# A chain of layer 0's query work spread over ScalarE and GpSimd in a one-core Perceiver kernel

## The chip, the cores and the metric

One core of one Trainium2 chip (trn2) runs the whole kernel as one launch. The metric is the device time of the launch in microseconds, the median over runs.

## What is computed

The reference takes a latent array `x` (4 batches x 128 rows x 128 features) through two layers. Layer 0 is cross-attention over a context of 2048 rows, then self-attention over 16 heads of the features, then a gated feed-forward block. Layer 1 is cross-attention over the same context with 16 heads of 8 and a key mask, then a self-attention block with gates, then a mixture of 8 experts. The part that matters here is the seam between the two layers:

```python
x = x + _L0_attn_ref(_layernorm(x), ...)      # "a" steps in the kernel
x = x + _L0_ffn_ref(_layernorm(x), ...)       # "f" steps
x = x + _L1_xattn_ref(_layernorm(x), ctx, ctx, mask, Wq, bq, ...)   # q = (ln(x) @ Wq + bq) / sqrt(8): "q" steps
```

## The kernel before, in words

Five engine queues (TensorE, ScalarE, VectorE, GpSimd, SyncE) are written out by hand, each as a fixed order of calls, and tied by semaphores. `at(name, b)` is the semaphore and value at which step `name` of batch `b` is done; each group of steps in `LINES` shares one semaphore, so an engine's order and the order in `LINES` agree.

**Layer 0** (`l0_*`) runs batch after batch: `i_` is the batch in cross-attention, `a_ = i_ - 1` the one in self-attention, `f_ = i_ - 2` the one in the feed-forward and query steps. Beside this it projects keys and values of layer 1 (`keys_pe`, `values_dve`, `key_rest_dve`, `key_first_act`, `key_second_act`, `key_third_pool`) and stores them to DRAM. A key is kept as the sum of three bf16 parts.

**The query steps of one batch**: `ln_norm_dve(v, "q_ln", b)` (L700), `q_turn_pe` (L460), `q_turned_act` (L621), `q_project_pe` (L465), `q_parts_dve` (L818), `x1_store_q` (L1222, SyncE stores the three parts to `q_stack`), `x1_load_q` (L1229, twelve loads spread them over the partitions). `q_parts_dve` is six VectorE instructions: add bias and scale out of PSUM into `q_f` (L822), then cast to bf16, subtract, cast, subtract, cast (L827, L830). Only batch 0's come inside layer 0; batches 1 to 3 have them in the next stage.

**Cross-attention of layer 1** (`x1_*`) has 16 units (4 batches x 4 groups of heads). A unit has 16 chunks: `rows_chunk` (L1269, a 64x128x512 bf16 product into one of three PSUM banks 4, 5, 7, the ring) and `max_chunk` (L1494, VectorE's maximum over it). After a unit's chunks VectorE reduces its maxima (L1498), GpSimd splits them into three bf16 columns (L1603 to L1610), TensorE transposes these (`turn_max_pe`, L1280) and ScalarE copies them (L1438). Then the unit's eight steps follow: `cols_chunk` (L1298), ScalarE's exponential (L1473), `values_chunk` (L1315). The maxima run 24 chunks (`AHEAD`) ahead: chunks 0 to 23 stand alone, then each step N carries two chunks. A chunk can be written once the use three places before it in the ring was read.

Chunk 0 waits for `q_in0` (batch 0's twelve query loads). The first `values_chunk` waits for `v_in0`, which SyncE loads in `l0_sync` after it has loaded batch 0's queries, the keys of units 3 and 2, and stored batch 3's keys and values.

The rest of layer 0's chains is put between the 24 chunks and the first steps, by lists in `x1_pe` (L1371), `x1_act` (L1458), `x1_dve` (L1531) and `x1_pool` (L1583): batch 1's query steps, batch 2's self-attention, feed-forward and query steps, and the first half of batch 3's self-attention. The rest of batch 3 (`LATE`) follows at the chunks of `LATE_STEPS` (L244), its query projection at chunk 70. Layer 0's attention steps use PSUM bank 2, its feed-forward and query steps bank 3; the late ones have places in the ring. `cols_chunk` writes banks 0 to 3, so its step N = 1 waits until banks 2 and 3 are read (L1289 to L1291).

On GpSimd, `a_root_pool` (L943) is a power over 32 columns.

## Time and profile before

| what | value |
|---|---|
| median of 3 runs | 449.82 us (448.47 to 457.2) |
| profiled execution, its own time | 453.36 us |
| its span, first to last instruction | 451.5 us |
| mean granted TensorE clock | 0.939 |
| TensorE busy | 380.6 us, 84% |
| VectorE busy | 317.9 us, 70% |
| ScalarE busy | 254.5 us, 56% |
| GpSimd busy | 112.9 us, 25% |

Layer 0 runs to about 110 us of the span, layer 1's cross-attention to about 330 us, the rest to the end. In the rows below an engine's name is PE (TensorE), DVE (VectorE), ACT (ScalarE), POOL (GpSimd) or SPq (SyncE's DMA queue), and Lnnn is a line of the kernel. Times are microseconds from the span's start.

### The profile page before, as it was taken

How to read it: one execution, taken by the hardware profiler on the slowest of the kernel's cores; microseconds unless marked ns; L12 is line 12 of the kernel's file. 1: busy time of each engine (PE TensorE's matmuls, PEld its weight loads, DVE VectorE, ACT ScalarE, POOL GpSimd, SP SyncE). 2: the span in 40 equal slices, each digit the busy share in tenths (PEclk: the TensorE clock that was granted, in tenths of full speed). 3: DMA queues.
4: the chain of work that ended last, by engine and by line, in shares of the span. 5: the costliest groups of instructions: out<-in, count | busy, mean ns of one | idle time of the engine just before them, and what ended most of it. 6: DMA issues, size and time to landing. Idle time of an engine off the chain costs nothing.

```text
span 451.5 us, 11646 instructions
## 1 busy us (share of the span) xinstructions
PE 380.6 (84%) x4698; PEld 253.4 (56%) x4698; DVE 317.9 (70%) x757; ACT 254.5 (56%) x423; POOL 112.9 (25%) x193
## 2 busy tenths in 40 slices
PE   1989788856669888899999999999896876999997
PEld 0666556635224444455555555555553444889996
DVE  4457454685877687999999999999568997543322
ACT  1355336153014556777777777777865585544442
POOL 3242829246150020100000000000104846321000
PEclk9999988998555698999999999999999999999999
DMA  8988492833881042245444444443323000000000
GB/s 243 362 300 242 156 281 58 298 97 86 298 181 53 22 102 74 70 98 124 116 98 108 121 113 98 102 118 94 97 76 93 1 2 2 0 1 3 12 1 12
DMA packets 31093, 49.83 MB, mean 110 GB/s; under 512 B 6480, under 2 KB 20120, under 8 KB 29144
## 3 DMA queue, kind: packets, MB, share of 16 engines
q1 hardware_dynamic: 30480, 48.84, 38.1%
q8 instruction: 37, 0.61, 0.6%
q10 hardware_dynamic: 432, 0.20, 0.5%
q0 software_dynamic: 128, 0.06, 0.1%
q14 instruction: 16, 0.13, 0.1%
HBM read 36.97 MB, written 12.12 MB: 109 GB/s over the span
## 4 chain that ended last, share of the span: by engine, by line
PE 48%; DVE 31%; ACT 8%; issue 7%; POOL 3%; DMA 2%; SPq 0%; DVEq 0%; ACTq 0%; POOLq 0%
DVE tC L1494 19%; PE ps L1315 7%; PE ps L2396 6%; PE ps L2379 6%; PE ps L1269 5%; ACT arena L1473 3%; PE ps L1298 3%; PE ps L363 3%; PE ps L403 3%; PE ps L375 2%; PE ps L379 2%; DMA arena<-in_ctx_t 2%; DVE arena L709 2%; DVE arena L734 1%; ACT arena L1438 1%
## 5 line engine op out<-in xcount | busy, mean ns | idle before, releaser
L1494 DVE TENSOR_REDUCE tC<-ps 128x1 f32<-128x512 f32 x256 | 161.2, 684 | 27.4 <-PE ps L1269 27.1
L1473 ACT ACTIVATE arena<-ps 128x1024 f32<-128x1024 f32 x128 | 129.7, 1024 | 39.6 <-PE ps L1298 36.7
L1315 PE MATMUL ps<-arena 128*9 128x128 f32 x2048 | 82.9, 281 | 6.6 <-ACT arena L1473 6.1
L1269 PE MATMUL ps<-arena 64*128 64x512 bf16 x256 | 67.6, 418 | 2.7 <-DVE tC L1494 2.6
L1298 PE MATMUL ps<-arena 64*128 64x128 bf16 x1024 | 58.1, 223 | 0.3 <-DVE arena L822 0.3
L1315 PEld LDWEIGHTS ps<-arena 128*9 128x9 f32 x2048 | 43.9, 91 | 24.0 <-ACT arena L1473 11.6
L1298 PEld LDWEIGHTS ps<-arena 64*128 64x128 bf16 x1024 | 41.4, 97 | 13.9 <-issue 3.0
L1269 PEld LDWEIGHTS ps<-arena 64*128 64x128 bf16 x256 | 18.0, 94 | 38.2 <-issue 21.9
L1603 POOL TENSOR_TENSOR tC<-tC 128x4 bf16<-128x4 f32 x16 | 3.4, 211 | 140.4 <-DVE tC L1498 140.4
L2429 ACT ACTIVATE arena<-ps,EC 128x256 f32<-128x256 f32 x64 | 26.0, 474 | 22.0 <-PE ps L2379 22.0
L2495 DVE SCALAR_TENSOR_TENSOR xN<-ps,small,xN 128x128 f32<-128x128 f32 x32 | 9.8, 347 | 31.2 <-PE ps L2396 31.1
L2396 PE MATMUL ps<-arena 128*128 128x128 f32 x256 | 31.3, 276 | 0.0
L2396 PEld LDWEIGHTS ps<-arena 128*128 128x128 f32 x256 | 30.7, 192 | 0.9
L2379 PE MATMUL ps<-arena 128*128 128x256 f32 x128 | 30.6, 382 | 0.0
L379 PEld LDWEIGHTS ps<-W,arena 128*128 128x128 f32 x128 | 18.1, 206 | 14.0 <-issue 7.2
L2379 PEld LDWEIGHTS ps<-arena 128*128 128x128 f32 x128 | 23.1, 190 | 3.0 <-DVE arena L2486 0.3
L959 POOL TENSOR_TENSOR arena<-arena 128x512 bf16<-128x512 f32 x16 | 18.5, 1163 | 21.7 <-ACT arena L568 21.7
L2248 POOL TENSOR_TENSOR arena<-arena 128x512 f32<-128x512 f32 x16 | 16.3, 1039 | 26.1 <-DVE arena L2148 26.1
L943 POOL TENSOR_TENSOR arena<-arena,small 128x32 f32<-128x32 f32 x4 | 21.9, 5469 | 3.3 <-DVE arena L759 3.3
L726 DVE TENSOR_TENSOR arena<-ps,R 128x512 f32<-128x512 f32 x16 | 11.0, 689 | 15.6 <-PE ps L379 15.5
L379 PE MATMUL ps<-W,arena 128*128 128x128 f32 x128 | 18.4, 290 | 3.9 <-DVE arena L726 3.9
L695 POOL TENSOR_TENSOR rstd<-var_eps,neg_half 128x1 f32<-128x1 f32 x12 | 6.6, 550 | 56.6 <-DVE var_eps L691 56.5
(276 smaller groups left out, 569.4 us busy)
## 6 DMA issues: line engine op xcount, KB each, us to landing
k_parts_d<-arena SPq DMA_DIRECT2D x4, 1536.0 KB, 7.2
arena<-k_parts_d SPq DMA_DIRECT2D x32, 192.0 KB
v_units<-arena SPq DMA_DIRECT2D x4, 1152.0 KB, 10.2
arena<-v_units SPq DMA_DIRECT2D x16, 288.0 KB, 6.6
arena<-in_ctx_t SPq DMA_DIRECT2D x8, 512.0 KB, 6.6
arena<-in_ctx SPq DMA_DIRECT2D x8, 512.0 KB, 8.9
arena<-k_parts_d SPq DMA_DIRECT2D x32, 128.0 KB
arena<-in_w SPq DMA_DIRECT2D x16, 256.0 KB, 3.7
```

The lines of the kernel that those rows point to most:

```text
L379: m = pe.matmul(bank(5, 128, 128 * (t % 4)), ctxT[b % 2][:, t * 128:(t + 1) * 128], mat("L1x_v"), start=True, stop=True)
L943: g.tensor_tensor(head_n, head_sq, half, ALU.pow).then_inc(line("a_headn"), 1)
L959: g.tensor_tensor(k_parts[b % 2][:, 2, at], k_rest[c % 2], k_parts[b % 2][:, 1, at], ALU.subtract).then_inc(sem("k3_done"), 1)
L1269: pe.matmul(bank(ring_bank("chunk", c)), q_of(n, 0)[rows, g_, :], k_slot[u][rows, g_, k_ * BANK:(k_ + 1) * BANK], start=True, stop=True).t ...
L1298: m = pe.matmul(bank((k2 % 2) * 2 + a_, 128, 256 * kk + 128 * g_), k_slot[u][rows, g_, kt * 128:kt * 128 + 128], q_of(n, 1)[rows, g_, :], ...
L1315: m = pe.matmul(ps[32 * h_:32 * h_ + PV_COLS, 6 * BANK:6 * BANK + 128], v_slot[u][:, kt * HQ * PV_COLS + h_ * PV_COLS:kt * HQ * PV_COLS + ...
L1473: act.activation(p_ring[k2 % 4], ps[:, 2 * BANK * (k2 % 2):2 * BANK * (k2 % 2) + 2 * BANK], ACT.Exp).then_inc(sem("exp1"), 1)
L1494: v.tensor_reduce(chunk_max[n % 2][:, at:at + 1], bank(ring_bank("chunk", c)), AX.X, ALU.max, negate=True).then_inc(sem("max_taken"), 1)
L2248: g.tensor_tensor(ss, ss, bc_in(neg_max2[:, 4 * (n % 8):4 * (n % 8) + 4], 128), ALU.add).then_inc(sem("c_sub"), 1)
L2379: pe.matmul(hidden_at(i_, t), w_all[:, e, 0, 128 * t:128 * t + 128], x_e[i_ % 2], start=True, stop=True).then_inc(sem("e_h"), 1)
L2396: m = pe.matmul(bank(OUT_AT[i_ % 2], 128, 128 * i2), h_e[i_ % 2][:, 256 * t + 128 * i2:256 * t + 128 * i2 + 128], w_all[:, e, 1, 128 * t:1 ...
L2429: act.activation(h_e[i_ % 2][:, 256 * t:256 * t + 256], hidden_at(i_, t), ACT.Relu, bias=EC[:, 2 * NE + e * FT + t:2 * NE + e * FT + t + 1 ...
```

## The change

1. `q_parts_dve` is split. ScalarE scales the projection out of PSUM and adds a pre-scaled bias (`q_scaled_act`, one instruction); GpSimd makes the three parts (`q_parts_pool`, five instructions). GpSimd also scales the bias (`q_bias_pool`).
2. In layer 0, `q_scaled_act` of batch 0 stands between `key_second_act(3, 0)` and `key_first_act(3, 1)`; `q_parts_pool` of batch 0 behind the root of batch 2's norm. `f_out_dve` of batch 1 leaves layer 0 and goes behind chunk 2.
3. Batch 3's norm transpose and projection use PSUM bank 0. So N = 0 waits for `a_qkn` of batch 3, N = 1 for `q_scaled` of batch 2.
4. Batch 3's self-attention steps come earlier among the 24 chunks and the query steps of batch 1 later; those of batch 2 come earlier. `f_turn_pe` waits until `q_scaled` of the batch before is done.
5. On GpSimd, the parts of batch 1 stand before the first unit's split of maxima, those of batch 2 before the second's, those of batch 3 before the fifth's.

The diff, without the lines that only carry the step lists of the semaphores and the renaming of `A_BANK`:

```diff
...
         LATE = B - 1
+
+        def in_bank(b):
+
+            return T_BANK[0] if b == LATE else A_BANK
+
         LATE_STEPS = [("a_scores", 28), ("a_mix", 33), ("a_out", 38), ("f_turn", 45), ("f_gates", 51), ("f_value", 57),
...
             pe.wait_ge(*at("f_ln_xh", b))
+            if b > 0:
+                pe.wait_ge(*at("q_scaled", b - 1))
             chain_free_pe(pe, "f_turn", b)
...
                     key_second_act(act, i_ + 1, 0)
+                    if f_ >= 0:
+                        q_scaled_act(act, f_)
                     key_first_act(act, i_ + 1, 1)
...
 
-        def q_parts_dve(v, b):
-
-            v.wait_ge(sem("in_bq"), 32)
-            v.wait_ge(*at("q1", b))
-            v.tensor_scalar(q_f, chain("q_project", b, 128, 128), bq_turned[:, :], 1.0 / math.sqrt(HD), ALU.add, ALU.mult
-                            ).then_inc(line("q_parts"), 1)
-            after(v, "q_out", 16 * len(Q_RUNS) * b)
+        def q_scaled_act(act, b):
+
+            if b == 0:
+                act.wait_ge(sem("bq_scaled"), 1)
+            else:
+                act.wait_ge(*at("q_parts", b - 1, 5))
+            act.wait_ge(*at("q1", b))
+            act.activation(q_f, chain("q_project", b, 128, 128), ACT.Identity, scale=1.0 / math.sqrt(HD), bias=bq_scaled[:, :]
+                           ).then_inc(line("q_scaled"), 1)
+
+        def q_bias_pool(g):
+
+            g.wait_ge(sem("in_bq"), 32)
+            g.tensor_scalar(bq_scaled[:, :], bq_turned[:, :], 1.0 / math.sqrt(HD), None, ALU.mult).then_inc(sem("bq_scaled"), 1)
+
+        def q_parts_pool(g, b):
+
+            g.wait_ge(*at("q_scaled", b))
+            after(g, "q_out", 16 * len(Q_RUNS) * b)
             for j in range(3):
-                v.wait_ge(*at("q_parts", b, 2 * j + 1))
-                v.tensor_copy(q_part[:, j, :], q_f).then_inc(line("q_parts"), 1)
+                if j > 0:
+                    g.wait_ge(*at("q_parts", b, 2 * j))
+                g.tensor_copy(q_part[:, j, :], q_f).then_inc(line("q_parts"), 1)
                 if j < 2:
-                    v.wait_ge(*at("q_parts", b, 2 * j + 2))
-                    v.tensor_tensor(q_f, q_f, q_part[:, j, :], ALU.subtract).then_inc(line("q_parts"), 1)
+                    g.wait_ge(*at("q_parts", b, 2 * j + 1))
+                    g.tensor_tensor(q_f, q_f, q_part[:, j, :], ALU.subtract).then_inc(line("q_parts"), 1)
 
...
                     if f_ >= 0:
-                        q_parts_dve(v, f_)
                         values_dve(v, i_ + 1, 1)
...
                 else:
-                    f_out_dve(v, f_)
                     a_scaled_dve(v, a_)
...
                     ln_root_pool(g, "a_ln", i_)
+                    if f_ >= 0:
+                        q_bias_pool(g)
+                        q_parts_pool(g, f_)
                     if a_ >= 0:
...
                 pe.wait_ge(sem("m_rows"), 2 * n + 2)
+            if N == 0:
+                pe.wait_ge(*at("a_qkn", LATE))
             if N == 1:
-                pe.wait_ge(*at("a_qkn", B - 1))
-                pe.wait_ge(*at("q_parts", B - 2, 1))
+                pe.wait_ge(*at("q_scaled", LATE - 1))
             after(pe, "exp1", N - 1)
...
                 if c == 2:
-                    q_turn_pe(pe, 1)
                     a_mix_pe(pe, 2)
                 if c == 3:
-                    q_project_pe(pe, 1)
+                    a_turn_pe(pe, 3)
                 if c == 4:
                     a_out_pe(pe, 2)
+                if c == 5:
+                    a_project_pe(pe, 3)
+                if c == 6:
+                    q_turn_pe(pe, 1)
+                if c == 7:
+                    q_project_pe(pe, 1)
                 if c == 8:
-                    a_turn_pe(pe, 3)
-                if c == 9:
                     f_turn_pe(pe, 2)
                 if c == 10:
-                    a_project_pe(pe, 3)
-                if c == 13:
                     f_gates_pe(pe, 2)
+                if c == 12:
+                    f_value_pe(pe, 2)
                 if c == 15:
-                    f_value_pe(pe, 2)
-                if c == 20:
                     q_turn_pe(pe, 2)
-                if c == 22:
+                if c == 17:
                     q_project_pe(pe, 2)
...
                 q_turned_act(act, LATE)
+            if now("q_project"):
+                q_scaled_act(act, LATE)
 
...
             a_exp_act(act, 2)
-            q_turned_act(act, 1)
             a_mix_act(act, 2)
             a_turned_act(act, 3)
+            a_squares_act(act, 3)
+            q_turned_act(act, 1)
+            q_scaled_act(act, 1)
             f_turned_act(act, 2)
-            a_squares_act(act, 3)
             f_gates_act(act, 2)
             q_turned_act(act, 2)
+            q_scaled_act(act, 2)
             act.wait_ge(sem("q_in0"), 16 * Q_DMAS)
...
                 ln_norm_dve(v, "q_ln", LATE)
-            if c == LATE_AT["q_project"] + 1:
-                q_parts_dve(v, LATE)
 
...
                     a_shift_dve(v, 2)
-                    ln_norm_dve(v, "q_ln", 1)
+                    a_sums_dve(v, 3)
                 if c == 1:
                     a_probs_dve(v, 2)
+                    a_norm_dve(v, 3)
+                if c == 2:
+                    f_out_dve(v, 1)
                 if c == 4:
-                    q_parts_dve(v, 1)
+                    ln_norm_dve(v, "q_ln", 1)
                 if c == 5:
...
                     f_sums_dve(v, 2)
-                    a_sums_dve(v, 3)
+                if c == 6:
+                    a_heads_dve(v, 3)
                 if c == 7:
-                    a_norm_dve(v, 3)
                     ln_norm_dve(v, "f_ln", 2)
-                if c == 12:
-                    a_heads_dve(v, 3)
+                if c == 9:
                     f_mix_dve(v, 2)
+                if c == 13:
+                    f_out_dve(v, 2)
+                if c == 14:
+                    ln_norm_dve(v, "q_ln", 2)
                 if c == 17:
-                    f_out_dve(v, 2)
-                if c == 19:
-                    ln_norm_dve(v, "q_ln", 2)
                     a_scaled_dve(v, 3)
-                if c == 23:
-                    q_parts_dve(v, 2)
             for N in range(ALL_STEPS):
...
 
+            ln_root_pool(g, "a_ln", 3)
             ln_root_pool(g, "q_ln", 1)
...
             ln_root_pool(g, "f_ln", 2)
-            ln_root_pool(g, "a_ln", 3)
             f_mix_pool(g, 2)
...
             out_bias_pool(g, 2)
+            q_parts_pool(g, 1)
             g.wait_ge(sem("m_zero"), 5)
             for n in range(ALL_UNITS):
+                if n == 1:
+                    q_parts_pool(g, 2)
                 if n == 2:
...
                     out_bias_pool(g, LATE)
+                if n == 4:
+                    q_parts_pool(g, LATE)
                 part = m_cols[n % 2]
...
                 g.tensor_tensor(part[:, :, 3], neg_max[n % 2], m_none, ALU.add).then_inc(sem("m_split"), 1)
```

## Rows read from the trace of the kernel before

**Rows 1.** Busy time by stage; columns: window, length, each engine's busy time (instructions), granted clock, DMA share, GB/s

```profile
110.00:139.30 29.30, 19.10 (x60) 7.89 (x60) 23.04 (x60) 3.83 (x14) 10.01 (x12) 0.50 0.74 206
139.30:157.70 18.40, 16.95 (x207) 8.72 (x208) 12.55 (x29) 9.60 (x13) 0.83 (x4) 0.59 0.12 33
...
154.00:156.00 2.00, 2.00 (x46) 1.10 (x46) 1.81 (x4) 1.48 (x3) 0.00 (x0) 0.87 0.00 0
...
205.00:312.00 107.00, 96.85 (x2007) 57.76 (x2011) 97.25 (x180) 84.47 (x104) 8.35 (x40) 1.00 0.46 111
```

**Rows 2.** Timeline, TensorE: start, length, line, operation, [idle before it <- releaser]

```profile
109.92 0.98 PE L1269 MATMUL ps<-arena 64*128 64x512 bf16 x3
...
140.03 0.61 PE L1298 MATMUL ps<-arena 64*128 64x128 bf16 x8 [0.28 <-DVE arena L822]
```

**Rows 3.** Timeline, VectorE

```profile
92.19 0.23 DVE L827 CAST arena<-arena 128x128 bf16<-128x128 f32 x1
...
105.58 0.29 DVE L810 SCALAR_TENSOR_TENSOR arena<-arena,ps 128x128 f32<-128x128 f32 x1 [3.76 <-PE ps L455]
105.90 1.20 DVE L813 SCALAR_TENSOR_TENSOR xN<-arena,xN 128x128 f32<-128x128 f32 x1
...
138.93 0.69 DVE L1494 TENSOR_REDUCE tC<-ps 128x1 f32<-128x512 f32 x1 [0.57 <-PE ps L1269]
...
187.47 0.34 DVE L822 TENSOR_SCALAR arena<-ps,bq_turned 128x128 f32<-128x128 f32 x1
...
189.24 3.67 DVE L1494 TENSOR_REDUCE tC<-ps 128x1 f32<-128x512 f32 x6
```

**Rows 4.** Timeline, SyncE's DMA queue (issue times)

```profile
92.44 1.44 SPq L1226 DMA_DIRECT2D q_stack<-arena  x3
99.64 7.62 SPq L1236 DMA_DIRECT2D arena<-q_stack  x12
...
125.33 1.77 SPq L1220 DMA_DIRECT2D arena<-v_units  x4
```

**Rows 5.** From issue to landing: all query stores (L1226), then the four value loads (L1220)

```profile
DMA to landing us min/median/max: 1.6/4.6/10.6
...
DMA to landing us min/median/max: 10.5/11.0/11.4
```

**Rows 6.** Timeline, GpSimd

```profile
54.25 0.24 POOL L1011 CAST arena<-arena 128x64 bf16<-128x64 f32 x1
...
127.30 5.50 POOL L943 TENSOR_TENSOR arena<-arena,small 128x32 f32<-128x32 f32 x1 [2.78 <-DVE arena L759]
...
135.18 0.45 POOL L954 TENSOR_TENSOR xN<-xN,R 128x128 f32<-128x128 f32 x1 [0.91 <-DVE xhN L700]
...
136.45 0.21 POOL L1610 TENSOR_TENSOR tC<-tC 128x4 bf16<-128x4 f32 x1
```

**Rows 7.** Chain that ended last, among the first chunks: start, length, what

```profile
113.56 0.54 PE ps L1269
114.09 0.72 PE ps L465 x2
...
119.99 1.19 DVE tC L1494 x2
...
121.49 0.48 PE ps L415
...
123.45 1.15 PE ps L419 x2
```

**Rows 8.** Timeline, ScalarE's copy at each unit's start (units 3 and 4, then two late ones)

```profile
188.01 0.27 ACT L1431 ACTIVATE tC<-ps 128x128 f32<-128x128 f32 x1
...
200.37 0.28 ACT L1431 ACTIVATE tC<-ps 128x128 f32<-128x128 f32 x1
...
314.23 0.28 ACT L1431 ACTIVATE tC<-ps 128x128 f32<-128x128 f32 x1
...
325.59 0.28 ACT L1431 ACTIVATE tC<-ps 128x128 f32<-128x128 f32 x1
```

More of the change, by code:

```diff
@@ L64, in build @@
             "x0_dve": [("rinv0", 1), ("x0_new", 1)],
-            "a_dve": [("a_ln_stats", 1), ("a_ln_mv", 1), ("a_ln_ve", 1), ("a_ln_xh", 1),
-                      ("a_res", 1), ("a_headsq", 1), ("a_headw", 1), ("a_headr", 1), ("a_qkn", 1), ("a_masked", 1),
+            "a_in_dve": [("a_ln_stats", 1), ("a_ln_mv", 1), ("a_ln_ve", 1), ("a_ln_xh", 1),
+                         ("a_res", 1), ("a_headsq", 1)],
+            "a_dve": [("a_headw", 1), ("a_headr", 1), ("a_qkn", 1), ("a_masked", 1),
                       ("a_nb", 1), ("a_rsum", 1), ("a_probs", 1), ("x1_new", 1)],
-            "a_pe": [("a_t", 1), ("a_qkv", 1), ("a_scores", 1), ("a_mo", 1), ("a_out", 1)],
+            "a_in_pe": [("a_t", 1), ("a_qkv", 1)],
+            "a_pe": [("a_scores", 1), ("a_mo", 1), ("a_out", 1)],
             "a_act": [("a_T", 1), ("a_sq", 1), ("a_vT", 1), ("a_exp", 1), ("a_mo_sb", 1)],
@@ L71, in build @@
             "f_dve": [("f_ln_stats", 1), ("f_ln_mv", 1), ("f_ln_ve", 1), ("f_ln_xh", 1), ("f_mix", 2), ("f_out", 1),
-                      ("x2_new", 1), ("q_ln_stats", 1), ("q_ln_mv", 1), ("q_ln_ve", 1), ("q_ln_xh", 1),
-                      ("q_parts", 6)],
+                      ("x2_new", 1), ("q_ln_stats", 1), ("q_ln_mv", 1), ("q_ln_ve", 1), ("q_ln_xh", 1)],
             "f_pe": [("f_t", 1), ("f_rk", 1), ("f_v", 1), ("q_t", 1), ("q1", 1)],
-            "f_act": [("f_T", 1), ("f_relu", 1), ("f_gate", 1), ("f_ksq", 1), ("q_T", 1)],
+            "f_act": [("f_T", 1), ("f_relu", 1), ("f_gate", 1), ("f_ksq", 1), ("q_T", 1), ("q_scaled", 1)],
+            "q_pool": [("q_parts", 5)],
             "f_pool": [("f_ln_rstd", 1), ("f_before", 2), ("q_ln_rstd", 1), ("x1_bo", 1)],
@@ L132, in build @@
         bq_turned = sb("bq_turned", [128, 1])
+        bq_scaled = sb("bq_scaled", [128, 1])
         wq_turned = sb("wq_turned", [128, 128])
@@ L414, in a_turn_pe @@
             pe.wait_ge(*at("a_ln_xh", b))
-            pe.transpose(bank(A_BANK, 128), xhN[:, b, :], ident).then_inc(line("a_t"), 1)
+            pe.transpose(bank(in_bank(b), 128), xhN[:, b, :], ident).then_inc(line("a_t"), 1)
         def a_project_pe(pe, b):
             pe.wait_ge(*at("a_T", b))
-            pe.matmul(bank(A_BANK, 256, 128), of(xhT, b), wnT[:, 0:256], start=True, stop=True)
-            pe.matmul(bank(A_BANK, 128, 384), wnT[:, 256:384], of(xhT, b), start=True, stop=True
+            pe.matmul(bank(in_bank(b), 256, 128), of(xhT, b), wnT[:, 0:256], start=True, stop=True)
+            pe.matmul(bank(in_bank(b), 128, 384), wnT[:, 256:384], of(xhT, b), start=True, stop=True
                       ).then_inc(line("a_qkv"), 1)
@@ L589, in a_turned_act @@
             act.wait_ge(*at("a_t", b))
-            act.activation(of(xhT, b), bank(A_BANK, 128), ACT.Copy).then_inc(line("a_T"), 1)
+            act.activation(of(xhT, b), bank(in_bank(b), 128), ACT.Copy).then_inc(line("a_T"), 1)
         def a_squares_act(act, b):
             act.wait_ge(*at("a_qkv", b))
-            act.activation(a_sq, bank(A_BANK, 256, 128), ACT.Square).then_inc(line("a_sq"), 1)
-            act.activation(a_vT, bank(A_BANK, 128, 384), ACT.Copy).then_inc(line("a_vT"), 1)
+            act.activation(a_sq, bank(in_bank(b), 256, 128), ACT.Square).then_inc(line("a_sq"), 1)
+            act.activation(a_vT, bank(in_bank(b), 128, 384), ACT.Copy).then_inc(line("a_vT"), 1)
         def a_exp_act(act, b):
@@ L770, in a_scaled_dve @@
             v.tensor_tensor(a_qkn.rearrange("p (g d) -> p g d", d=HD),
-                            bank(A_BANK, 256, 128).rearrange("p (g d) -> p g d", d=HD), bc_in(head_r, HD), ALU.mult
+                            bank(in_bank(b), 256, 128).rearrange("p (g d) -> p g d", d=HD), bc_in(head_r, HD), ALU.mult
                             ).then_inc(line("a_qkn"), 1)
@@ L1149, in build @@
         LATE_READ = {"a_scores": "a_masked", "a_mix": "a_mo_sb", "a_out": "x1_new", "f_turn": "f_T",
-                     "f_gates": "f_gate", "f_value": "f_out", "q_turn": "q_T", "q_project": "q_parts"}
+                     "f_gates": "f_gate", "f_value": "f_out", "q_turn": "q_T", "q_project": "q_scaled"}
         def ring_free_pe(pe, kind, i_):
@@ L1222, in x1_store_q @@
         def x1_store_q(sp, b):
-            sp.wait_ge(*at("q_parts", b, 6))
+            sp.wait_ge(*at("q_parts", b, 5))
             for (j0, j1), (c0, c1) in Q_RUNS:
```

## Prediction, made before the changed kernel was timed

> **What bounds the kernel now.** I read the busy time by stage first. From 205 to 312 us VectorE is busy 97.25 of 107 us at a granted clock of 1.00: its chunk maxima set the pace there [rows 1]. Of the change only what lies ahead of that stretch can move the end. The stretch with chunks 0 to 23 (110 to 139.3) keeps VectorE busy 23.04 of 29.3 us and TensorE 19.10, at a granted clock of 0.50, which is the 1.2 GHz level. Neither is full: the two wait for each other in turns, step by step of the chains put between the chunks. The next stretch, the first eight steps, is 18.4 us long with TensorE busy 16.95, at a mean clock of 0.59; the clock is back (0.87 in the window from 154) only near its end [rows 1]. Then the timelines: chunk 0 starts at 109.92 [rows 2], the maximum of chunk 23 at 138.93 [rows 3]. So the 24 chunks take 29.0 us, where 24 maxima at half of 1.19 us each need 14.3 [rows 7].
>
> Ahead of chunk 0, SyncE's timeline counts. VectorE's last cast of batch 0 ends at 92.42 [rows 3], the stores are issued at 92.44, the twelve loads from 99.64 to 107.26, and chunk 0 waits for the last of them [rows 4]. I bound its landing: no sooner than 107.26 plus the shortest landing of a query store, 1.6, is 108.9 [rows 5]; no later than 109.9, since chunk 0 starts then, right behind other work and with no idle time shown [rows 2].
>
> **Part 1, layer 0: VectorE's relief buys nothing, and the query gate comes later.** VectorE loses six instructions of batch 0 (the same six took 189.24 - 187.47 = 1.77 us for batch 3) and batch 1's `f_out_dve`, which waited 3.76 us for TensorE and then took 1.20 us for an instruction next to GpSimd [rows 3]. By the sum of these TensorE would be ready for chunk 0 some 2 to 3 us earlier, near 107.5. But the queries are not: ScalarE's scaling ends near 91.0 (estimate: VectorE's took its place 1.77 ahead of 92.42, at 90.65, and it lasts 0.34), and then GpSimd needs three casts and two subtractions. At 64 columns a cast took 0.24 us; the add at 128 columns took 0.45, and the four splits of 0.21 fill 135.63 to 136.66, so 0.07 to 0.08 goes between two [rows 6]. I take 0.34 for a cast of 128 columns (estimate between 0.24 and 0.45) and 0.45 for a subtraction: 3 x 0.34 + 2 x 0.45 + 4 x 0.08 = 2.25 us, so the parts are ready at 93.3, 0.85 later than before. The bounds are 5 x (0.24 + 0.08) = 1.6 (all as the cast of 64 columns) and twice 2.25, if GpSimd has to share with VectorE: 0.2 to 3.1 later. All of SyncE's list behind them shifts by as much. Chunk 0 then starts between 109.7 and 110.8; I take 110.1, +0.2 us on 109.92. `q_bias_pool` (one column, in GpSimd's idle time before the scaling is done) and batch 0's `q_scaled_act` (in ScalarE's idle time) I cost at nothing; if they stood bare they would cost 0.3 us each.
>
> **Part 2, the 24 chunks.** I laid the new order out by hand from chunk 0's start (t = 0), with the durations of the slow clock: a chunk 0.54, a pair of f32 products 0.72, the transpose of 128 rows 0.44, the projection of batch 3 1.15 + 0.43, a maximum 0.60 [rows 7], 0.04 for each hand-over, ScalarE's copies 0.28. A chunk waits for the maximum three places back, and each engine keeps its list. The stations:
> - Batch 2's probabilities are ready at t = 3.4; its `a_mix` product at 4.2, batch 3's transpose at 5.2, batch 2's `a_out` at 6.5, batch 3's projection ends at 8.6. Before, that transpose sat behind a maximum, two norms and six query instructions and began at 11.6 (121.49) [rows 7].
> - Batch 1's transpose ends at 9.6, its projection at 10.9, batch 2's at `f_turn` 11.9. Its mixes wait for GpSimd (two scalings of a 128-column tile, 1.2 us by my estimate from the add's 0.45 and the handing over) until 13.8, then the gates end at 15.0 and the value product at 16.9.
> - Batch 2's `x2_new` and sums end at 19.4 (behind the maximum of chunk 13). GpSimd's root and the norm (1.0 together) give `q_turn` at 20.4 to 20.8, its projection at 22.7.
> - Chunk 21 ends at 24.8. The transpose of the maxima needs GpSimd: norm of batch 2 at 20.4, out bias 0.45, batch 1's parts 2.25, the four splits 1.15 (135.63 to 136.66) [rows 6], so 24.3. It is half a microsecond early. `a_root_pool` (5.50) [rows 6] is done by 18.9, half a microsecond before it is in the way.
> - Chunk 23's maximum starts at t = 26.6, against 29.0 before: 2.4 us less.
>
> To that comes the wait of step N = 1 for the first of batch 2's six query instructions, 0.28 us [rows 2]: ScalarE now reads that bank at t = 23. `values_chunk` 0 would start near 138.1. The value loads were issued at 125.33 and landed 10.5 to 11.4 later, by 136.7; with the shift of 0.85 they are there at 137.6 [rows 4, 5]. This is close: whatever is gained above another 0.5 us in this part is lost to that wait. The whole part: 0.2 - 2.4 - 0.3 = -2.5 us. Its lower bound is nothing gained (each new wait as long as those removed), the upper one -3.5.
>
> **Part 3, batch 3's parts.** VectorE's six instructions at chunk 71 (from 187.47 to 189.24, 1.77 us) go from a stretch that VectorE nearly fills [rows 3]. They are not worth all of it: the unit around them took 200.37 - 188.01 = 12.4 us, a late unit 325.59 - 314.23 = 11.4 us [rows 8]. I take this difference, 1.0. Bounds: 0 and 1.77. ScalarE's `q_scaled_act` of 0.28 us there frees the ring's bank behind one exponential, as early as VectorE did; GpSimd's parts have the time until the fifth unit's maxima. At the second unit, batch 2's parts on GpSimd must wait for batch 1's stores to land, before the split of maxima; that split has several chunks of slack.
>
> **GpSimd beside VectorE.** VectorE's L813 took 1.20 us at 105.90, with a GpSimd subtraction running, where its neighbour L810 took 0.29 [rows 3]. Fifteen instructions of GpSimd are new in this region; VectorE's maxima, out of PSUM, show no such growth next to the 5.50 us power (pieces of 0.60 in the chain). One clash of an SBUF instruction costs up to the GpSimd instruction's rest, 0.45; I take none and keep 1 us in the range.
> The Trainium skill, GPSIMD Engine Reference, section Key points, says that GpSimd shares its SBUF interfaces with VectorE and contends with VectorE's two-port modes or two SBUF inputs. The row at 105.90 agrees. By that rule both subtractions of batch 0 meet VectorE's key instructions at 91 to 93 us, and the parts would be ready 0.3 to 0.5 us later still: 446.7 in place of 446.3.
>
> **Sum.** The profiled execution took 453.36 us (span 451.5 and 1.86 around it). -2.5 - 1.0 = -3.5 gives 449.9 for it. It lies 3.5 above the median of the runs, 449.82; the median becomes 446.3.
>
> **Rivals.**
> 1. *The queues eat it: within 1 us of before.* GpSimd is now in line twice: for batch 0's parts (chunk 0's gate) and for the first split of maxima. With 4.5 us for a set of parts in place of 2.25, chunk 0 comes 2.25 later (the bound of 3.1 less the 0.85 taken), and the maxima's transpose 1.8 later (2.25 less the 0.5 of slack). -3.5 + 2.25 + 1.8 = +0.55 at the worst, half of the two terms leaves -1.5. Time 448.3 to 450.4. For it: the first split of maxima stood right behind the out bias on GpSimd already [rows 6]. Against it: the cast's 0.24. Chance 0.2.
> 2. *The clock comes back sooner.* TensorE's clock fell at about 110 and was back at about 154.5, though TensorE was almost always busy from 139.3 on [rows 1]. The first eight steps took 18.4 us against 11.4 of a late unit [rows 1, 8]; the slow clock has most of these 7 us. If the denser order brings the clock back up to 10 us earlier, it gives back 0.38 us for each (a step is 2.3 us against 1.42): up to -3.8 more, 442.5; with a clock that never falls, down to 438. Chance 0.15.
> 3. *Slower: the clock comes back later.* TensorE now runs into fresh holes early in the steps: the value loads' landing, and the waits of batch 3's late chain at chunks 33 and 38, that stay. If each resets what the clock waits for and it comes back after N = 16 in place of N = 8, eight more steps run at 2.3 in place of about 1.7 (estimate between 2.3 and the 1.42 of late units): 8 x 0.6 = +4.8, less 3.5: 451.1. With a second such fall, 455. It decides from 9 us of further slow clock on. Chance 0.07.
> 4. *The change doesn't carry over*: the prologue is shorter, but `v_in0` or the second unit's keys, behind a longer query store, hold the steps back as before. Only part 3 is left: 448.8. Chance 0.08.
>
> **How the numbers follow.** The forecast has 0.5 with its own range of 444 to 448. The range for 8 in 10 takes rivals 1 and 4 and the half of rival 2 with the clock back sooner: 441 to 450.5. About 2%, 9 us, is what a measurement of this kernel can tell from no change. Faster by over 2%, below 440.8, needs rival 2 in its strong form: 0.08. Slower by over 2%, above 458.8, needs rival 3 twice over: 0.02. Within: 0.90.
>
> **What would show it.** In the profile after: chunk 0 within 1 us of 110, with TensorE idle ahead of it and VectorE too; GpSimd's five instructions at some 2.3 us a set; chunk 23's maximum some 26.6 us after chunk 0; no idle time of VectorE ahead of `f_out`; the first `values_chunk` at 138 +- 1, perhaps waiting for a DMA; the unit with chunk 71 near 11.4; from then on every row of before, 3.5 us earlier. I am wrong if chunk 0 starts before 109, if the maxima's transpose waits for GpSimd by more than 0.5 us, or if the granted clock in 110 to 150 is another than before.

## The result, and the profile after

The changed kernel has a median of 445.06 us (440.76 to 447.18, 4 runs) against 450.6 us (448.47 to 457.2, 4 runs) of the kernel before on the same chip: ratio 0.9892, 95% interval 0.9848 to 0.9937. In a second set of runs it was 442.29 us (6 runs) against 449.59: 0.9841, 0.9806 to 0.9876. The forecast was 446.3 with a range of 441 to 450.5. The gain is 5.5 and 7.3 us in the two sets, where the sum said 3.5. The two intervals overlap. The ratios are formed from fast runs alone: runs over 1.5% above a kernel's fastest are left out of them.

The profiled execution of the changed kernel took 443.57 us, with a span of 441.7 us at a mean granted clock of 0.957; before, 453.36 and 451.5 at 0.939. So its span is 9.8 us shorter, more than the medians differ; where the surplus comes from is worked out below. In what follows "before" is the kernel before and "after" the changed one.

Busy time by stage of after: window, length, busy time (instructions) of TensorE, its weight loads, VectorE, ScalarE, GpSimd, then the granted clock, DMA share, GB/s.

```profile
68.00:72.00 4.00, 4.00 (x28) 3.47 (x29) 3.25 (x6) 3.79 (x9) 3.59 (x5) 1.00 0.00 0
110.00:137.00 27.00, 20.65 (x91) 9.48 (x91) 22.09 (x54) 6.00 (x16) 11.67 (x18) 0.51 0.79 215
136.00:138.00 2.00, 2.00 (x35) 0.94 (x27) 1.17 (x2) 0.74 (x1) 0.29 (x1) 0.55 0.07 16
138.00:140.00 2.00, 2.00 (x33) 1.24 (x29) 1.65 (x5) 0.91 (x2) 1.43 (x4) 1.00 0.15 49
...
200.00:305.00 105.00, 95.10 (x1970) 56.70 (x1968) 94.71 (x175) 82.88 (x103) 7.45 (x36) 1.00 0.46 107
```

The steady stretch is as it was [rows 1]. The clock is another matter: it is back at full speed from 138, where before still had 0.87 in the window from 154 [rows 1].

Timeline of after, TensorE: start, length, line, operation, count, [idle before it <- releaser].

```profile
90.29 1.05 PE L387 MATMUL ps<-W,arena 128*128 128x128 f32 x8
...
107.34 0.59 PE L1295 MATMUL ps<-arena 64*128 64x512 bf16 x3 [1.03 <-DMA arena<-q_stack]
110.48 0.80 PE L442 MATMUL ps<-tF,arena 128*128 128x128 f32 x2 [2.56 <-DVE arena L798]
...
131.86 0.38 PE L1306 MATMUL ps<-ident_bf,tC 128*6 128x128 bf16 x4
...
135.21 1.04 PE L1342 MATMUL ps<-arena 128*9 128x128 f32 x16 [0.35 <-ACT arena L1505]
```

Chunk 0 starts at 107.34, not 110.1, and waits 1.03 us for the query loads; before it waited for nothing [rows 2]. The transpose of the maxima at 131.86 and the first `values_chunk` at 135.21 wait neither for GpSimd nor for a DMA.

Timeline of after, VectorE.

```profile
89.24 0.29 DVE L766 SCALAR_TENSOR_TENSOR xN<-xhN,xN 128x128 f32<-128x128 f32 x1
89.45 0.68 DVE L738 TENSOR_TENSOR arena<-ps,R 128x512 f32<-128x512 f32 x1
...
103.34 1.13 DVE L777 TENSOR_SCALAR arena<-arena 128x32 f32<-128x32 f32 x1 [4.04 <-POOL arena L966]
...
111.53 0.28 DVE L822 SCALAR_TENSOR_TENSOR arena<-arena,ps 128x128 f32<-128x128 f32 x1
...
129.47 0.21 DVE L777 TENSOR_SCALAR arena<-arena 128x32 f32<-128x32 f32 x1
```

`f_out_dve` (L822) runs at 111.53 with no idle time ahead of it, where it had waited 3.76 us [rows 3]. At 89.45 the sums of the next key step (L738) stand where batch 0's six query instructions stood.

Timelines of after, GpSimd, then SyncE's queue (issue times).

```profile
89.87 0.29 POOL L852 CAST arena<-arena 128x128 bf16<-128x128 f32 x1 [0.63 <-ACT arena L837]
90.25 0.43 POOL L855 TENSOR_TENSOR arena<-arena 128x128 f32<-128x128 f32 x1
...
91.61 0.29 POOL L852 CAST arena<-arena 128x128 bf16<-128x128 f32 x1
...
103.29 2.25 POOL L982 TENSOR_TENSOR arena<-arena 128x512 bf16<-128x512 f32 x2
...
129.35 0.29 POOL L852 CAST arena<-arena 128x128 bf16<-128x128 f32 x1
...
130.46 0.21 POOL L1646 TENSOR_TENSOR tC<-tC 128x4 bf16<-128x4 f32 x1
```

```profile
91.92 1.44 SPq L1252 DMA_DIRECT2D q_stack<-arena  x3
98.19 7.62 SPq L1262 DMA_DIRECT2D arena<-q_stack  x12
...
123.88 1.77 SPq L1246 DMA_DIRECT2D arena<-v_units  x4
```

A set of parts takes 91.90 - 89.87 = 2.03 us on GpSimd. The twelve loads are issued 1.45 us sooner than before and chunk 0 starts 107.34 - 98.19 = 9.15 us after the first of them is issued; before these were 10.28 us [rows 2, 4].

**The spans laid out from one marker.** ScalarE's exponential of batch 2 in layer 0 (L574 before, L584 after) lies ahead of everything that was changed. It starts at 66.70 in before and 66.78 in after, and every distance below is counted from it or from a later point that all kernels have: chunk 0, the first exponential of layer 1's steps, and ScalarE's copies at the units' starts [rows 8]. Timeline, ScalarE, of before, then of after:

```profile
66.70 2.00 ACT L574 ACTIVATE arena<-arena,small 128x2048 f32<-128x2048 f32 x1 [0.98 <-DVE small L718]
...
139.36 1.02 ACT L1473 ACTIVATE arena<-ps 128x1024 f32<-128x1024 f32 x1 [1.39 <-PE ps L1298]
```

```profile
66.78 2.00 ACT L584 ACTIVATE arena<-arena,small 128x2048 f32<-128x2048 f32 x1 [0.98 <-DVE small L730]
...
134.04 1.94 ACT L1505 ACTIVATE arena<-ps 128x1024 f32<-128x1024 f32 x2 [0.93 <-PE ps L1325]
```

| us | before | before, run again | after | after, run again |
|---|---|---|---|---|
| batch 2's exponential to batch 3's | 28.59 | 28.58 | 26.01 | 27.27 |
| to chunk 0 | 43.22 | 43.20 | 40.56 | 42.06 |
| chunk 0 to the first exponential of the steps | 29.44 | 29.41 | 26.70 | 26.03 |
| that one to the copy at unit 3's start | 48.65 | 48.70 | 43.42 | 46.47 |
| of this, the first of the three units | 19.29 | 19.34 | 15.31 | 17.26 |
| from there to the next (chunk 71) | 12.36 | 12.37 | 11.26 | 11.25 |
| the clock is back, after the first exponential | 15.2 | 15.2 | 3.8 | 8.9 |

The last row is worked out from windows of 2 us or less: a window of 2 us at 0.84 has the clock back 0.64 us after its start. Of the 9.8 us between the profiled executions, 2.66 lie ahead of chunk 0, 2.74 in the 24 chunks, 5.23 in the first three units and 1.10 at chunk 71. That makes 11.73; 1.85 are lost behind that unit and 0.08 ahead of the marker, where nothing was changed. Of the 1.85 all but 0.25 are lost behind the copy that ends the last of the units (330.60 in after, 341.99 in before). There after's clock fell for some 7 us, and before's did not fall until the last microseconds; that this is the whole of the loss is not shown. Busy time of after:

```profile
339.00:346.00 7.00, 6.46 (x42) 2.42 (x34) 5.16 (x9) 3.03 (x6) 6.92 (x8) 0.51 0.01 4
```

### The profile page after: what moved, and what is told of

Its sections match the earlier page's. It is cut to its first block, busy times and chain, and to the rows that moved or that the text cites. A ratio compares the mean times of both kernels' runs of the same rounds, so it can differ in the third digit from the quotient of the medians.

```text
span 441.7 us, 11649 instructions
## 1 busy us (share of the span) xinstructions
PE 375.0 (85%) x4698; PEld 250.9 (57%) x4698; DVE 312.3 (71%) x733; ACT 255.4 (58%) x427; POOL 119.9 (27%) x214
## 4 chain that ended last, share of the span: by engine, by line
PE 46%; DVE 30%; ACT 8%; issue 6%; POOL 4%; DMA 3%; SPq 2%; DVEq 0%; ACTq 0%; POOLq 0%
DVE tC L1526 19%; PE ps L2432 7%; PE ps L2415 6%; PE ps L1342 6%; PE ps L1295 4%; ACT arena L1505 4%; PE ps L371 3%; PE ps L1325 2%; PE ps L411 2%; PE ps L383 2%; PE ps L387 2%; DMA arena<-in_ctx_t 2%; SPq L1262 2%; DVE arena L721 1%; ACT arena L1466 1%
## 5 line engine op out<-in xcount | busy, mean ns | idle before, releaser
L1342 PE MATMUL ps<-arena 128*9 128x128 f32 x2048 | 81.0, 276 | 7.1 <-ACT arena L1505 6.2
L1295 PE MATMUL ps<-arena 64*128 64x512 bf16 x256 | 65.2, 408 | 2.4 <-DVE tC L1526 1.2
L1325 PE MATMUL ps<-arena 64*128 64x128 bf16 x1024 | 56.1, 219 | 0.0
L1325 PEld LDWEIGHTS ps<-arena 64*128 64x128 bf16 x1024 | 40.3, 95 | 12.8 <-ACT arena L1505 1.3
L1295 PEld LDWEIGHTS ps<-arena 64*128 64x128 bf16 x256 | 17.8, 93 | 36.3 <-issue 22.4
L982 POOL TENSOR_TENSOR arena<-arena 128x512 bf16<-128x512 f32 x16 | 18.4, 1156 | 21.7 <-ACT arena L578 21.7
L738 DVE TENSOR_TENSOR arena<-ps,R 128x512 f32<-128x512 f32 x16 | 11.0, 689 | 14.0 <-PE ps L387 13.9
L383 PE MATMUL ps<-arena,W 128*128 128x512 f32 x32 | 18.7, 670 | 1.4 <-DMA arena<-in_ctx_t 1.4
```

The lines of the kernel that those rows point to most:

```text
L383: pe.matmul(bank(4 + 2 * (c % 2)), mat("L1x_k"), ctxT[b % 2][:, c * BANK:(c + 1) * BANK], start=True, stop=True).then_inc(sem("k_proj"), 1)
L982: g.tensor_tensor(k_parts[b % 2][:, 2, at], k_rest[c % 2], k_parts[b % 2][:, 1, at], ALU.subtract).then_inc(sem("k3_done"), 1)
L1295: pe.matmul(bank(ring_bank("chunk", c)), q_of(n, 0)[rows, g_, :], k_slot[u][rows, g_, k_ * BANK:(k_ + 1) * BANK], start=True, stop=True).t ...
L1325: m = pe.matmul(bank((k2 % 2) * 2 + a_, 128, 256 * kk + 128 * g_), k_slot[u][rows, g_, kt * 128:kt * 128 + 128], q_of(n, 1)[rows, g_, :], ...
L1342: m = pe.matmul(ps[32 * h_:32 * h_ + PV_COLS, 6 * BANK:6 * BANK + 128], v_slot[u][:, kt * HQ * PV_COLS + h_ * PV_COLS:kt * HQ * PV_COLS + ...
```

## The experiments

**The changed kernel again, and the kernel before again.** No edit.

> The changed kernel once more, on the same chip as its parts. Theory A (my sum: order of the chains and VectorE's relief): 3.5 us faster than the kernel before, whatever the clock does. Theory B (the clock): the profiled execution's larger gain (443.57 against 453.36) came with TensorE's full clock back at 137.5 in place of 154.5; then the time changes between executions by 3 to 7 us with the point at which the clock comes back, and the median gain stays near 5 us. In the profile: A chunk 23's maximum some 26 us after chunk 0, in either; B gives the first unit's length 15 us with the early clock, 18 with the late one.

> The kernel before, profiled once more, since its first profiled execution (453.36) lay above its median. If the 19.3 us of its first unit and the full clock's return at 154.5 belong to the kernel, both come again; if the clock's return moves by itself, this one may have 15 to 18 us and a span near 448. Chunk 0 to the first exponential: 29.4 us, unit with chunk 71: 12.4 us, in either case.

Measured: 442.29 us for the changed kernel (440.76 to 444.99), given above; the kernel before in place of the changed one 451.62 (10 runs), ratio 1.0009 (0.9968 to 1.0049). The two columns of the table show what repeats. Before's intervals repeat within 0.05 us, its first unit and the late return of its clock among them, so both belong to that kernel. After's don't: batch 3's exponential comes 26.01 or 27.27 us after batch 2's. The reason is in the windows from 68 to 72. Busy time, first of before, then of the changed kernel run again:

```profile
68.00:72.00 4.00, 4.00 (x16) 2.84 (x17) 2.93 (x5) 3.13 (x8) 3.19 (x4) 0.65 0.00 0
```

```profile
68.00:72.00 4.00, 4.00 (x17) 2.98 (x17) 1.83 (x4) 2.71 (x7) 2.66 (x4) 0.63 0.00 0
```

In both TensorE's clock falls for some 3 us; in the profiled execution of after it did not (1.00 in the first fence). With this fall and batch 0's parts on VectorE the interval was 28.58 or 28.59 in four executions, with the fall and the parts on GpSimd 27.26 or 27.27 in four, without the fall 27.33 and 26.01 in one and three. So the fall costs 1.26 us, whatever the kernel, and the parts 1.3. The profiled execution of after was lucky by 1.26.

The changed kernel run again has one more such fall, ahead of chunk 0, that neither execution of before has. Busy time, first of before, then of the changed kernel run again:

```profile
94.00:98.00 4.00, 1.14 (x9) 0.90 (x8) 3.21 (x9) 2.71 (x4) 1.67 (x3) 1.00 0.46 116
```

```profile
94.00:98.00 4.00, 2.62 (x7) 1.59 (x7) 2.85 (x4) 3.73 (x9) 3.60 (x6) 0.61 0.36 82
```

It costs TensorE 0.8 us: from batch 3's exponential to where TensorE is ready for chunk 0 it is 13.52 us in the profiled execution of after, which has no such fall, and 14.36 in this one. Here the query loads come later still, so chunk 0 does not show it.

**Only the split of the work: the old order.** All four batches' scaling goes to ScalarE and the parts to GpSimd; chunks, banks and `f_out_dve` stay as before.

```diff
-                        q_parts_dve(v, f_)
...
+                    if f_ >= 0:
+                        q_bias_pool(g)
+                        q_parts_pool(g, f_)
...
-                if c == 23:
-                    q_parts_dve(v, 2)
```

> The kernel before with the split alone: scaling on ScalarE, the parts on GpSimd, every chain in its old place, and batch 3's norm in the old bank. Theory A: the gain is VectorE's 1.0 us at chunk 71 and 0.3 to 1.0 in the 24 chunks, so 1 to 2 us faster than before. Theory B: no gain beyond what the clock's state gives. Rival (the queues eat it): batch 0's parts on GpSimd end 0.5 to 1 us later than before and chunk 0 with them, so within 0.5 us of before.

Measured: 446.44 us, ratio 0.9917 (0.9883 to 0.9951). 28.91 us from chunk 0 to the first exponential, 45.13 for the three units, 11.25 at chunk 71. The clock was back 4.9 us after the first exponential. (Batch 1's parts stand earlier on GpSimd here than in the changed kernel, ahead of batch 2's norms, so this is not quite the change less its order.)

**Only the order: all six instructions on VectorE.** The new order, bank 0 and the moved `f_out_dve`, with batch 1's six behind chunk 8, batch 2's scaling behind chunk 18 and its parts behind chunk 28, where batch 1's stores have landed.

```diff
-            q_scaled_act(act, 1)
...
+                if c == 8:
+                    q_scaled_dve(v, 1)
+                    q_parts_dve(v, 1)
...
+                if c == 18:
+                    q_scaled_dve(v, 2)
```

> The changed kernel's order of chains and its bank for batch 3's norm, but all six query instructions back on VectorE (batch 0 in layer 0 as before, batch 1 behind chunk 8, batch 2's scaling behind chunk 18 and its parts behind chunk 28, batch 3 behind chunk 71). Theory A: of my -2.5 us for the 24 chunks about 1.5 stays, as VectorE has 1.8 us more in them, and batch 3's 1.0 is lost: 1 to 2 us faster than before, 2 slower than the changed kernel. If the split is all that counts: as before.

Measured: 444.98 us, ratio 0.9907 (0.9882 to 0.9932). 28.04 us, 46.02 us, 12.29 us; the clock back after 5.1 us. In the 24 chunks the two halves of the change gain 0.5 and 1.4 us alone and 2.7 (26.70) to 3.4 (26.03) together. A likely reason, not shown by itself: the new order sets the parts of batches 1 and 2 beside VectorE's maxima only when they are on GpSimd. The 0.5 may be the clock's alone, as is said in part 2 below.

**Batch 3's six instructions back on VectorE.**

```diff
+            if c == LATE_AT["q_project"] + 1:
+                q_late_dve(v, LATE)
...
-                if n == 4:
-                    q_parts_pool(g, LATE)
```

> The changed kernel with batch 3's six query instructions back on VectorE behind chunk 71, all else as changed. Theory A: 1.0 us slower than the changed kernel, and the unit with chunk 71 12.4 us long in place of 11.3. If that stretch hides them: no difference. If they are on the path in full: 1.8 us.

Measured: 444.16 us, ratio 0.9896 (0.9854 to 0.9937), 1.9 us above the changed kernel in the same set, with intervals that overlap. The unit itself is sharper. Timeline of this kernel, ScalarE's copy at the start of that unit and of the next:

```profile
177.88 0.27 ACT L1468 ACTIVATE tC<-ps 128x128 f32<-128x128 f32 x1
...
190.18 0.28 ACT L1468 ACTIVATE tC<-ps 128x128 f32<-128x128 f32 x1
```

and the same two in after:

```profile
177.46 0.27 ACT L1459 ACTIVATE tC<-ps 128x128 f32<-128x128 f32 x1
...
188.72 0.28 ACT L1459 ACTIVATE tC<-ps 128x128 f32<-128x128 f32 x1
```

12.30 against 11.26: 1.04 us for six instructions of 1.77 us. The late unit takes 11.36 to 11.38.

**Extra products to hold the clock, in before and in after.** 51 products of a tile of zeros into the unused bank 6 in before, 55 in after (its expectation says 59): one behind each of the 24 chunks, the others ahead of the steps that wait. They compute nothing of the output.

```diff
+            def fill(n):
+                for _ in range(n):
+                    pe.matmul(bank(6, 128), zeros, zeros, start=True, stop=True)
...
                 rows_chunk(pe, c)
+                fill(1)
```

> The kernel before with 51 extra products of a zero tile into the unused bank 6 among chunks 0 to 23 (one behind each chunk, more ahead of the waits of TensorE), so that TensorE never rests there. If idle time is what lowers the clock: granted clock 1.00 throughout 110 to 150, the 24 chunks 2 to 4 us shorter, the first unit near 14 us in place of 19.3, so 6 to 9 us faster. If the clock falls all the same: each extra product costs 0.36 x 2 us on the way, up to 10 us slower.

> The changed kernel with 59 such products. Theory A and the clock as the price of the holes: clock 1.00 in 107 to 150, 24 chunks in 23 to 24 us in place of 26 to 26.7 unless VectorE bounds them, the first unit 14 us in place of 15.3 to 17.3; then the first values product waits for its DMA (landed near 136). 2 to 5 us faster than the changed kernel. If the clock falls all the same: up to 10 us slower.

Busy time of before with the products, then of after with them:

```profile
114.00:116.00 2.00, 2.00 (x8) 1.34 (x7) 0.67 (x1) 0.55 (x2) 0.00 (x0) 0.50 1.02 303
116.00:118.00 2.00, 2.00 (x11) 1.15 (x9) 1.18 (x4) 0.00 (x0) 0.00 (x0) 0.95 1.00 389
117.00:154.00 37.00, 33.97 (x342) 21.83 (x344) 31.37 (x77) 12.23 (x23) 10.38 (x15) 1.00 0.49 128
```

```profile
110.00:137.00 27.00, 26.79 (x167) 17.90 (x165) 23.22 (x59) 5.08 (x17) 12.19 (x18) 1.00 0.81 216
...
161.00:165.00 4.00, 4.00 (x64) 1.80 (x68) 1.56 (x3) 3.07 (x7) 0.00 (x0) 0.57 0.00 1
...
171.00:175.00 4.00, 4.00 (x57) 1.80 (x50) 3.10 (x8) 2.16 (x3) 0.92 (x4) 0.57 0.65 123
```

In before the products do not keep the clock from falling, but it is back at 116. Its first unit then takes 14.82 us in place of 19.34, its first three 44.04 in place of 48.70, and 1.6 us of the 4.66 go back: with the products between them the chunks take 30.98 us in place of 29.41, where 2 to 4 us less were expected. 449.45 us, ratio 0.9965 (0.9919 to 1.0011), which is not told apart from no change; the kernel before in the same set had 1.0009. This sizes the late return of the clock: with the order of before it costs 4.5 us in the first unit.

In after the clock stays up from before chunk 0 to 161. The first unit takes 14.18 us, 1.1 less than the 15.31 of after's profiled execution and 3.1 less than the 17.26 of the changed kernel run again. But the clock fell in the second and in the third unit, which took 15.21 and 15.26 us; in the profiled execution of after it fell in neither, and they took 14.15 and 13.96. So the three units took 44.65 us here and 43.42 there. Chunk 0 is 0.9 us later than in the changed kernel run again (42.96 us from the marker), and the 24 chunks took 27.11 us, 0.4 to 1.1 longer than without the products. In this execution they cost what they gain. Its four runs took 437.53 to 446.38 us, median 445.44; no ratio was formed. Three of them, the profiled one among them, had a mean granted clock of 0.969 to 0.973. The one of 437.53 us had 0.999, and no trace of it was kept. What a clock that never falls is worth in after stays open.

**Chunk 0 waits for six of the twelve query loads.** It reads only what these bring.

```diff
-                                     ).then_inc(sem(f"q_in{b % 2}"), 16)
+                                     ).then_inc(sem("q_first" if b == 0 and k_ == 0 else f"q_in{b % 2}"), 16)
...
+                if n == 0:
+                    pe.wait_ge(sem("q_first"), 8 * Q_DMAS)
```

> The changed kernel, but chunk 0 waits only for the six query loads that its products read, not for all twelve (the others are waited for ahead of the first maxima's copy). If the query loads hold chunk 0, as the profile's wait for the DMA says, chunk 0 starts 0.4 to 1.2 us sooner, right behind TensorE's earlier work, and the kernel is 0.5 to 1 us faster, unless the value loads hold the first steps. If not: no difference.

Measured: 442.76 us, ratio 0.9859 (0.979 to 0.9927), beside 442.29 of the changed kernel. Timeline, TensorE, of this kernel, then of the changed kernel run again:

```profile
107.90 0.39 PE L1403 MATMUL ps<-tC 128*128 128x128 f32 x2
108.22 0.74 PE L1298 MATMUL ps<-arena 64*128 64x512 bf16 x3
```

```profile
106.88 0.39 PE L1400 MATMUL ps<-tC 128*128 128x128 f32 x2
107.70 0.59 PE L1295 MATMUL ps<-arena 64*128 64x512 bf16 x3 [0.43 <-DMA arena<-q_stack]
```

The wait of 0.43 us is gone, and chunk 0 comes 41.78 us after the marker in place of 42.06. More was not to be had: this execution too had a fall of the clock at about 96 to 100, and TensorE itself was ready no sooner than in the other (41.63). The total shows nothing of it.

**Batch 0's six instructions by themselves, in both directions.** These two came last, when the table had shown that layer 0 itself had become shorter.

Only batch 0's off VectorE, batches 1 to 3 and the order as before:

```diff
-                        q_parts_dve(v, f_)
...
+                        q_parts_pool(g, f_)
```

The changed kernel with batch 0's back on VectorE:

```diff
+                        q_late_dve(v, f_)
...
-                        q_parts_pool(g, f_)
```

> The kernel before, with the six query instructions of batch 0 alone moved to ScalarE and GpSimd; batches 1 to 3 keep theirs on VectorE and the old order stays. Theory A (VectorE's relief in layer 0 is worth 1.3 us, because batch 0's six instructions stood ahead of batch 3's sums there): from batch 2's last exponential to batch 3's in layer 0 the time falls from 28.6 to 27.3 us (26.0 where the granted clock does not dip near 70 us), chunk 0 comes some 42.0 us after batch 2's exponential instead of 43.2, then 29.4 us to the first exponential of the scores and 12.3 to 12.4 for the unit with chunk 71, both as before; total 1.2 to 2.5 us below before. Theory B (the prediction's part 1: the relief buys nothing, the query gate comes 0.2 to 0.8 later): spacing 28.6, chunk 0 at 43.4, total as before or 0.5 above. If the clock comes back after 154 as before, the first three units take some 48.7 us together; if it comes back sooner here too, the order of the chunks is not what does it.

> The changed kernel with batch 0's six query instructions back on VectorE in layer 0; batches 1 to 3 and the new order as changed. Theory A: the spacing in layer 0 is 28.6 us again (27.3 without the dip), chunk 0 some 43.2 us after batch 2's exponential (TensorE-bound, query loads not waited for), the 24 chunks 26.0 to 26.7 us, the unit with chunk 71 11.25; total 1.2 us above the changed kernel, 443.5 against before's 450. Theory B: spacing as in the changed kernel, total 0.2 us below it. A clock that comes back 13 us or more ahead of before's 154 here as well says that the new order does it.

Measured: 448.07 us, ratio 0.9937 (0.9887 to 0.9987), and 444.19 us, ratio 0.9899 (0.9848 to 0.9951). With batch 0's alone the interval in layer 0 was 26.01 us (no fall of the clock at 68), chunk 0 came after 40.78 us, which is 42.04 with the fall, the first exponential 29.02 us later, and the three units took 48.62 us with the clock back after 15.1 us: Theory A, and before's clock. (Its profiled execution took 454.71 us, 4 us more than the others behind the third unit; it is read up to there only.) The other kernel gives 28.58 us in layer 0, as Theory A has it, but chunk 0 came after 42.10 us, not 43.2. Theory A missed that. Timeline of this kernel, TensorE:

```profile
108.39 0.68 PE L1302 MATMUL ps<-arena 64*128 64x512 bf16 x3
```

Its chunk 0 starts at 108.39, 9.18 us after its first query load was issued, at 99.21, and is not shown waiting. So there the loads and TensorE are ready together: TensorE gained by the moved `f_out_dve` most of what it lacked from the parts. From batch 3's exponential to chunk 0 it is 13.52 us, as to TensorE's readiness in after, and 14.63 in before. That kernel's clock was back 8.9 us after the first exponential.

## Why the prediction was right, and where it was not

**The total.** 446.3 was forecast; 445.06 and 442.29 came. The forecast was of the right size, its sum was 2 to 4 us short, and two of its terms were mis-sized or missing. Against the executions run again, which both have the fall at 68: chunk 0 -1.14, the 24 chunks -3.38, the first three units -2.23, chunk 71 -1.12, together -7.87. Their spans, 443.2 and 451.0, are 7.8 apart. The 2.23, and 0.4 to 1.1 of the 3.38, are the clock's, as is worked out below; 4.5 to 5.2 us are left for what the sum put at 3.5. Most of that difference is chunk 0.

**Part 1, chunk 0 (forecast +0.2): mis-sized, and by this the sign was wrong.** Two numbers of it nearly held. A set of parts took 2.03 us where 2.25 was said, and the queries were ready 0.66 later by the marker (25.74 us from it to the stores' issue in before, 26.40 in the changed kernel run again; +0.85 was said). TensorE would be ready 2 to 3 us earlier: in the profiled execution of after it was, 2.4 (40.56 + 1.26 - 1.03 = 40.79 against 43.22); in the changed kernel run again, with its further fall of the clock, 1.6 (42.06 - 0.43 = 41.63 against 43.20). The prediction's own sign of being wrong, a chunk 0 ahead of 109, is met: 107.34 and 107.70. The step that failed is the landing of the query loads. It was bounded between 108.9 and 109.9, and a value near the upper end was taken. Where a kernel shows this wait, chunk 0 comes 9.08 to 9.15 us after the first load's issue (three executions), which puts the landing of before at 108.7 to 108.8, just under the lower bound of 108.9 (an estimate, as before shows no such wait). Added to that, the loads were issued 6.27 and 6.58 us behind the stores in the two executions of after and 7.20 and 6.92 in those of before; the row for this in before was one execution's. So 0.66 of delay met 1.2 us of slack (109.92 less 108.7) and 0.3 to 0.9 of quicker stores. "VectorE's relief buys nothing" is then wrong by 1.1 us: before has it as a row that was not read. Timeline of before, TensorE:

```profile
93.07 1.16 PE L379 MATMUL ps<-W,arena 128*128 128x128 f32 x8 [1.43 <-DVE arena L726]
```

TensorE waits 1.43 us for L726, VectorE's instruction right behind batch 0's six. In after the same product starts at 90.29 without a wait. The last two experiments split the rest: the parts alone bring chunk 0 from 43.2 to 42.0, the moved `f_out_dve` alone to 42.1, both together to 42.1, because then the loads hold it. Whichever comes second is worth nothing at chunk 0.

**Part 2, the 24 chunks (forecast 29.0 to 26.6, plus 0.28): right, somewhat small.** The forecast puts the first exponential 29.44 - 2.4 - 0.28 = 26.8 us behind chunk 0; it came after 26.70 in the first execution and after 26.03 to 26.05 in three others. In these three the clock fell 4.1 to 5.3 us behind chunk 0, in the first 3.1, in before 0.2 to 0.3, so more of the chunks ran at full speed. With before's order this is worth 0.4 us: the kernel with batch 0's parts alone has 3.2 and 29.02 in place of 29.41 (and the kernel with only the split has 3.1 and 28.91). With the new order, falls at 1.5 and 3.1 go with 26.74 and 26.70, those at 4.1 to 5.3 with 26.03 to 26.05. So 0.4 to 1.1 us of the 3.38 are this, and the other 2.3 to 3.0 are the order with its parts. The later fall is not simply that of an earlier chunk 0: from the marker it came at 43.4 to 44.0 us in eight executions, and at 46.3 to 47.1 in these three, which all have a further fall in layer 0 (as two of the eight have). `f_out_dve` without idle time, the split of maxima ready before it is wanted and the values not waited for are as said. The transpose at 131.86 found the split done since 130.67: 1.2 us of slack, where 0.5 was said. The value loads, issued at 123.88, landed ahead of 135.21.

**Rival 2, the clock, happened in part (0.15 given).** The forecast's own condition for being wrong, another granted clock between 110 and 150, is met. In the changed kernel's executions it was back 3 to 9 us after the first exponential, in before 15. The rival priced a microsecond of it at 0.38. It lies in the first unit: 11.4 us sooner took that from 19.29 to 15.31 us in the first executions, 6.3 sooner from 19.34 to 17.26 in the second ones, 0.33 to 0.35 for each. By this the changed kernel's executions do differ with the clock, as Theory B of its run again had it (15 us with the early clock, 18 with the late one). The second and third unit took 14.0 to 14.2 us each, or 15.1 to 15.3 where the clock fell for some 3 us in them, whatever the kernel. In before it fell in the second, in the changed kernel run again in the third, and in the profiled execution of after in neither, which is 1.2 of its 5.23. Busy time, before and after:

```profile
168.00:172.00 4.00, 4.00 (x54) 2.26 (x58) 1.44 (x3) 2.20 (x6) 0.00 (x0) 0.57 0.07 21
```

```profile
168.00:172.00 4.00, 3.79 (x77) 2.30 (x78) 3.75 (x10) 2.56 (x4) 0.96 (x4) 1.00 0.59 151
```

With before's clock the gain would have been 2 to 5 us less. Both halves of the change bring it about alone (4.9 and 5.1 us); batch 0's parts alone do not. What decides it stays open. TensorE's busy time around the first exponential does not tell the kernels apart: in the 6 us behind the first exponential it was 5.72 in before and 5.65 in after, in the 7 us ahead of it 4.35 in before and 3.83 in the kernel with only the split, whose clock came back early.

**Part 3, chunk 71 (forecast -1.0): right.** -1.10 and -1.12, and 1.04 by the experiment that undoes it.

**Rivals 1, 3 and 4 did not occur.** GpSimd took 2.03 us a set, not 4.5; it made the queries 0.66 later and held the maxima's transpose nowhere. No clock came back later. Rival 4's hold by `v_in0` is excluded by the row at 135.21.

**GpSimd beside VectorE.** The forecast took no clash. Nothing of the new GpSimd instructions is seen on VectorE's path, but the old ones may be: L777, on 32 columns, took 1.13 us at 103.34 while GpSimd ran L982 (128x512, from 103.29), and 0.21 at 129.47 beside one of the new casts (from 129.35). The Trainium skill, GPSIMD Engine Reference, section Key points, says that GpSimd shares its SBUF interfaces with VectorE and contends with it in its two-port modes or with two SBUF inputs. The row at 103.34 agrees, if that instruction runs in such a mode, which no row tells; the one at 129.47 shows nothing of it, so not every GpSimd instruction costs its neighbour that. The forecast's 446.7 by that rule, 0.3 to 0.5 us later queries, is not borne out: the set of parts took less than was assumed, beside VectorE's sums out of PSUM (L738 at 89.45).

## What to carry to other kernels

When work leaves an engine, look at the instruction right behind it on that engine and who waits for it, before saying that the relief buys nothing; here one row with 1.43 us of idle time was worth 1.3. Where two things become ready at nearly the same time, bound the one that is not shown waiting from below: its slack decides whether a delay costs anything. And compare executions from a common marker ahead of the change, piece by piece; one execution's lucky clock was worth 1.26 us in layer 0 and 1.2 in a unit here, each as much as a term of the sum.

## What was unexpected of the hardware

The granted clock between 110 and 155 is not the same in two executions of one kernel: after had it back at 137.8 and at 142.6. It came back 15.1 to 15.2 us after the first exponential in all three executions that keep the old order, have batches 1 and 2 on VectorE and have no extra products, in before with TensorE busy 5.72 of the first 6 us of that time at half the clock. Short falls of some 3 us come and go between executions: one at 94 to 98 in the changed kernel run again and not in its first execution, each worth 0.8 to 1.3 us where it showed. And 51 small products in the holes of the chunks brought it back at 116 instead of 154.
